# Attention with the probabilities stored keys first, and the row maxima found in a pass of their own

### What does this kernel compute?

```python
K = jnp.einsum('bpd,ihd->biph', x, W_K)      # x is the layernormed input; 16 heads of 64
Q = jnp.einsum('bpd,ihd->biph', x, W_Q)
V = jnp.einsum('bpd,ihd->biph', x, W_V)
scores = jnp.einsum('biph,biqh->biqp', K, Q)
scores = jnp.where(mask[None, None, :, :], scores, NEG_INF)   # causal
attn = jax.nn.softmax(scores / np.sqrt(d_head), axis=-1)
z = jnp.einsum('biph,biqp->biqh', V, attn)
out = jnp.einsum('bqf,df->bqd', z_flat, W_O)                  # x = x + out
```

### What does the change do?

Each pair of heads is now worked through in blocks of 512 queries, c. For each block a first pass, `peakscore`, makes scores of the high parts alone, with queries on the partitions, and VectorE reduces them to the maximum of each row, for both heads at once. `turn` multiplies these maxima by an identity so that they lie along a row, and ScalarE copies them out. `score` makes the tile again with 128 keys on the partitions and 512 queries along the row: four products of high and low parts and one that adds the negated maximum, each for two heads on 64 contraction rows each. ScalarE takes the exponential of both heads' banks in one instruction, GpSimd sets the masked part of a diagonal tile to zero, and `value` multiplies four such tiles in a row by the values, and by ones for the sums. The division by the sum comes once for each block, on its 512 outputs. The list scheduler is replaced by a fixed order; seven probability tiles can wait, and PSUM is three rings of two banks, one bank for the outputs and one for the sums.

The core of the diff; most of the lines that it takes away stand in the listing above and are left out:

```diff
+WAITING = 7
+RUN = 4
+AHEAD = 20
...
+    peaks = [(p, c, t, k) for p in range(PAIRS) for c in range(NC) for t in range(TPC) for k in range(c + 1)]
+    tiles = [(p, c, t) for p in range(PAIRS) for c in range(NC) for t in range(TPC * (c + 1))]
+    PER = len(tiles) // PAIRS
+    first_peak = {(p, c): peaks.index((p, c, 0, 0)) for p in range(PAIRS) for c in range(NC)}
+    first_tile = {(p, c): tiles.index((p, c, 0)) for p in range(PAIRS) for c in range(NC)}
+    pe, later = [], []
+    done = 0
+    def emit_peaks(upto):
+        nonlocal done
+        while done < min(upto, len(peaks)):
+            for (p, c), n in first_peak.items():
+                if p and n - 6 == done:
+                    pe.append(("project", p, c))
+                elif not p and max(n - 3, 0) == done:
+                    pe.append(("project", p, c))
+            pe.append(("peakscore",) + peaks[done])
+            done += 1
+    projected_v = set()
+    def emit_v(b):
+        for p in range(PAIRS):
+            for m in range(NC):
+                if (p, m) not in projected_v and first_tile[p, m] - 7 <= b:
+                    projected_v.add((p, m))
+                    pe.append(("vproject", p, m))
+    emit_peaks(TPC)
+    emit_v(0)
+    emit_peaks(2 * TPC)
+    pe.append(("turn", 0, 0))
+    turned = {(0, 0)}
+    runs = [tiles[i:i + RUN] for i in range(0, len(tiles), RUN)]
+    next_run = 0
+    for b, (p, c, t) in enumerate(tiles + [(None, None, None)] * 24):
+        emit_peaks(min(b + AHEAD, 2 * TPC + 2 * (b + 1)))
+        for q, d in first_peak:
+            if (q, d) not in turned and first_peak[q, d] + TPC * (d + 1) <= done:
+                turned.add((q, d))
+                later.append((b + 1, ("turn", q, d)))
+        if p is not None:
+            for due, it in [x for x in later if x[1] == ("turn", p, c)]:
+                later.remove((due, it))
+                pe.append(it)
+            pe.append(("score", p, c, t))
+        emit_v(b)
+        for due, it in [x for x in later if x[0] <= b]:
+            later.remove((due, it))
+            pe.append(it)
+        while next_run < len(runs) and RUN * (next_run + 1) + 1 <= b:
+            run = runs[next_run]
+            pe.append(("value",) + run[0])
+            next_run += 1
+            q, d, last = run[-1]
+            if last == TPC * (d + 1) - 1:
+                later += [(b + 2, ("spread", q, d)), (b + 6, ("out", q, d))]
...
-        ps = [ctx.enter_context(nc.psum_tensor(f"at_ps{i}", [P, BANK], F32)) for i in range(8)]
-        ring = ps[:RING]
-        turn_ps = ps[RING:RING + 2]
-        z_ps = ps[RING + 2][:, 0:2 * P]
+        ring = [ctx.enter_context(nc.psum_tensor(f"at_ring{i}", [P, 2, BANK], F32)) for i in range(RING)]
+        z_ps = ctx.enter_context(nc.psum_tensor("at_z", [P, BANK], F32))
+        l_ps = ctx.enter_context(nc.psum_tensor("at_l", [P, BANK], F32))
+        ps = [ring[i // 2][:, i % 2, :] for i in range(2 * RING)] + [z_ps[:, :], l_ps[:, :]]
 
...
+        k_hi, k_lo, q_hi, q_lo = ([sb(f"{n}{i}", [P, T], F32R) for i in range(2)] for n in ("k_hi", "k_lo", "q_hi", "q_lo"))
+        v = [sb(f"v{i}", [P, NT, P]) for i in range(2)]
+        probT = [sb(f"probT{i}", [P, 2, BANK]) for i in range(WAITING)]
...
+        nmax = sb("nmax", [P, 2, TPC, 2, NC])
+        peak = [sb(f"peak{i}", [P, TPC, P], F32R) for i in range(2)]
+        shift = [sb(f"shift{c}", [P, BANK], F32R) for c in range(NC)]
+        l_sb, share = sb("l_sb", [P, BANK]), sb("share", [P, BANK])
+        z_sb = [sb(f"z_sb{i}", [P, BANK]) for i in range(2)]
...
+                    kind, p, c = it[:3]
+                    if kind == "select":
+                        t = it[3]
+                        n, at = tile_no[p, c, t] % WAITING, skipped(c, t)
+                        pool.wait_ge(s_exp, count_of["act", "exp", p, c, t])
+                        tile = probT[n][:, :, at:at + P]
+                        pool.affine_select(out=tile, in_=tile, compare_op=ALU.is_ge, fill=0.0, base=0,
+                                           pattern=[[0, 2], [1, P]], channel_multiplier=-1).then_inc(s_select, 1)
+                    else:
+                        g = NC * p + c
+                        pool.wait_ge(s_share, g + 1)
+                        pool.wait_ge(s_z, g + 1)
+                        pool.tensor_tensor(z_sb[g % 2][:, :], z_sb[g % 2][:, :], share[:, :], ALU.mult).then_inc(s_zn, 1)
 
...
+                        _, _, _, t, k = it
+                        w = BANK if k < c else (t + 1) * P
+                        dve.wait_ge(s_peakscore, count_of["pe", "peakscore", p, c, t, k])
+                        dve.tensor_reduce(nmax[:, g % 2, t, :, k], ring[use_of["peakscore", p, c, t, k] % RING][:, :, 0:w], AX.X, ALU.max,
+                                          negate=True).then_inc(s_max, 1)
...
+                        at = peak[g % 2][:, :, :].rearrange("p t (h r) -> p t h r", r=DH)[:, :, :, 0]
+                        dve.tensor_reduce(at, nmax[:, g % 2, :, :, 0:c + 1], AX.X, ALU.min).then_inc(s_peak, 1)
...
+                        dve.reciprocal(share[:, :], ring[use_of["spread", p, c] % RING][:, 0, :]).then_inc(s_share, 1)
...
+                        act.wait_ge(s_score, count_of["pe", "score", p, c, t])
+                        if n >= WAITING:
+                            act.wait_ge(s_value, count_of[("pe", "value") + run_of[tile_at[n - WAITING]]])
+                        act.activation(probT[n % WAITING][:, :, at:BANK], ring[use_of["score", p, c, t] % RING][:, :, at:BANK],
+                                       ACT.Exp).then_inc(s_exp, 1)
...
+                    kind, p, c = it[:3]
+                    g = NC * p + c
+                    if kind != "value":
+                        free_banks(it)
+                        banks = ring[use_of[it] % RING]
+                    if kind == "peakscore":
+                        _, _, _, t, k = it
+                        w = BANK if k < c else (t + 1) * P
+                        pe.wait_ge(s_hi, count_of["act", "high", p, c])
+                        for h in range(2):
+                            last = pe.matmul(banks[:, h, 0:w], q_hi[p % 2][head(h), (TPC * c + t) * P:(TPC * c + t + 1) * P],
+                                             k_hi[p % 2][head(h), k * BANK:k * BANK + w], start=True, stop=k < c)
+                        if k == c:
+                            for i in range(2):
+                                for h in range(2):
+                                    last = pe.matmul(banks[:, h, w - P:w], pick[i][head(h), :], mask[i][head(h), :], start=False, stop=i == 1)
+                        last.then_inc(s_peakscore, 1)
                     elif kind == "turn":
+                        pe.wait_ge(s_peak, g + 1)
+                        for t in range(TPC):
+                            last = pe.matmul(banks[:, 0, t * P:(t + 1) * P], peak[g % 2][:, t, :], identr[:, :], start=True, stop=True)
+                        last.then_inc(s_turn, 1)
+                    elif kind == "score":
+                        t = it[3]
+                        at = skipped(c, t)
+                        queries = slice(c * BANK + at, (c + 1) * BANK)
+                        keys = slice(t * P, (t + 1) * P)
+                        pe.wait_ge(s_lo, count_of["dve", "low", p, c])
+                        pe.wait_ge(s_shift, g + 1)
+                        for a, b in ((k_hi, q_hi), (k_hi, q_lo), (k_lo, q_hi), (k_lo, q_lo)):
+                            for h in range(2):
+                                pe.matmul(banks[:, h, at:BANK], a[p % 2][head(h), keys], b[p % 2][head(h), queries], start=a is k_hi and b is q_hi, stop=False)
+                        for h in range(2):
+                            last = pe.matmul(banks[:, h, at:BANK], onesr[head(h), :], shift[c][head(h), at:BANK], start=False, stop=True)
+                        last.then_inc(s_score, 1)
                     elif kind == "value":
+                        t0 = it[3]
+                        tiles = range(t0, t0 + RUN)
+                        pe.wait_ge(s_exp, count_of["act", "exp", p, c, t0 + RUN - 1])
+                        pe.wait_ge(s_v, NC * p + (t0 + RUN - 1) // TPC + 1)
+                        if t0 + RUN > TPC * c:
+                            pe.wait_ge(s_select, count_of["pool", "select", p, c, t0 + RUN - 1])
+                        if t0 == 0 and g:
+                            pe.wait_ge(s_z, g)
+                        for t in tiles:
+                            at = skipped(c, t)
+                            for h in range(2):
+                                pe.matmul(z_ps[head(h), at:BANK], v[p % 2][:, t, head(h)], probT[tile_no[p, c, t] % WAITING][:, h, at:BANK],
+                                          start=t == 0, stop=t == TPC * (c + 1) - 1)
+                        for t in tiles:
+                            at = skipped(c, t)
+                            for h in range(2):
```

(223 more changed lines are left out.)

204 lines of the change are left out of this document (33 added, 171 removed).

### Where does the old version spend its time?

How to read it: one execution, slowest core, us unless ns; L and a number is a source line. 1 busy time by engine, 2 the same in 40 slices (tenths; PEclk the granted TensorE clock), 3 DMA queues, 4 the chain that set the end, 5 groups by cost and what they waited for, 6 DMA issues and landing times. The chain is left out here.

```text
span 1358.8 us, 24424 instructions
## 1 busy us (share of the span) xinstructions
PE 1173.5 (86%) x7936; PEld 855.3 (63%) x7936; DVE 957.3 (70%) x2108; ACT 794.6 (58%) x2192; POOL 829.2 (61%) x813
## 2 busy tenths in 40 slices
PE   5999999999999999999999999999973585885285
PEld 4666667676767767676676667676753582443285
DVE  5878677867776786878677777867743355998254
ACT  6777576767757775766677576766721342322053
POOL 0675668757866775887576768757852443552433
PEclk9899999999999999999999999999995796998588
DMA  4950200200020011002000200200000221000023
GB/s 124 125 141 16 48 1 1 52 12 1 1 63 1 1 32 32 1 1 63 1 1 8 57 1 1 50 14 1 1 1 17 57 61 32 1 0 1 29 60 98
DMA packets 52689, 41.18 MB, mean 30 GB/s; under 512 B 14177, under 2 KB 41442, under 8 KB 52578
## 3 DMA queue, kind: packets, MB, share of 16 engines
q1 hardware_dynamic: 50018, 34.50, 11.9%
q0 software_dynamic: 2560, 5.26, 1.2%
HBM read 13.49 MB, written 9.48 MB: 17 GB/s over the span
## 5 line engine op out<-in xcount | busy, mean ns | idle before, releaser
L325 POOL TENSOR_SCALAR at_prob<-at_prob,at_scale 128x512 f32<-128x512 f32 (+1 forms) x480 | 656.2, 1383 | 5.6
L353 DVE TENSOR_REDUCE at_nmax<-at_ps 128x1 f32<-128x512 f32 (+3 forms) x640 | 375.9, 603 | 154.1 <-PE at_ps L519 150.5
L434 ACT ACTIVATE at_prob<-at_ps,at_nmax 128x512 f32<-128x512 f32 (+3 forms) x640 | 393.1, 623 | 44.6 <-DVE at_nmax L353 43.7
L530 PE MATMUL at_ps<-ident,at_prob 128*128 128x128 f32 x2176 | 328.7, 275 | 23.4 <-DVE at_probT L376 19.1
L530 PEld LDWEIGHTS at_ps<-ident,at_prob 128*128 128x128 f32 x2176 | 255.7, 140 | 110.5 <-issue 52.6
L516 PE MATMUL at_ps<-at_k_st,at_q_parts 128*128 128x512 f32 (+3 forms) x640 | 285.1, 445 | 6.1 <-ACT at_prob L434 3.6
L448 ACT ACTIVATE at_probT<-at_ps 128x512 f32<-128x512 f32 (+1 forms) x288 | 165.1, 573 | 212.2 <-PE at_ps L530 188.0
L545 PE MATMUL at_ps<-at_probT,at_v 128*64 128x256 f32 (+1 forms) x2304 | 270.1, 374 | 12.3 <-DVE at_probT L376 12.3
L519 PE MATMUL at_ps<-at_k_st,at_q_parts 128*128 128x512 f32 (+3 forms) x640 | 253.1, 396 | 0.0
L376 DVE COPY at_probT<-at_ps 128x512 f32<-128x512 f32 (+1 forms) x288 | 189.0, 656 | 68.1 <-PE at_ps L530 64.7
L545 PEld LDWEIGHTS at_ps<-at_probT,at_v 128*64 128x64 f32 x2304 | 155.2, 136 | 107.1 <-issue 48.5
(11 more groups left out here) (189 smaller groups left out, 1364.1 us busy)
## 6 DMA issues: line engine op xcount, KB each, us to landing
at_q_parts<-at_q_parts SPq DMA_DIRECT2D x64, 256.0 KB, 3.5
f_xs<-slots_in SPq DMA_DIRECT2D x48, 64.5 KB
slots_in<-zeros SPq DMA_DIRECT2D x2, 1536.0 KB, 19.4
wall<-in_L_ffn_w_dram SPq DMA_DIRECT2D x1, 2048.0 KB, 19.8
wall<-in_L_ffn_w_dram SPq DMA_DIRECT2D x4, 512.0 KB, 6.1
f_got<-slots_out SPq DMA_DIRECT2D x8, 256.0 KB, 3.6
out_dram<-x SPq DMA_DIRECT2D x4, 256.0 KB, 2.4
slots_out<-f_ys,f_back POOLq DMA_INDIRECT x48
```

The source lines that it names most:

```text
L325: pool.tensor_scalar(cols, cols, scale[:, k, u, c:c + 1], None, ALU.mult).then_inc(s_fix["pool"], 1)
L353: dve.tensor_reduce(nmax[:, j % 2, u % 4, c:c + 1], bank, AX.X, ALU.max, negate=True).then_inc(s_max, 1)
L434: act.activation(prob[j % 2][u % 4][:, c * BANK:c * BANK + w], ring[use_of["score", p, u, c] % RING][:, 0:w], ACT.Exp, bias=nmax[:, j % 2, ...
L530: last = pe.transpose(turn_ps[h][:, b * P:(b + 1) * P], prob[j % 2][2 * i + h][:, t * P:(t + 1) * P], ident[:, :])
```

### How fast was the old version?

| | |
|---|---|
| time, median of 3 | 1363.31 us (1360.38 to 1364.28) |
| the profiled execution's own time | 1360.53 us |
| its span | 1358.8 us |
| TensorE (PE) busy | 1173.5 us, 86% |
| VectorE (DVE) busy | 957.3 us, 70% |
| ScalarE (ACT) busy | 794.6 us, 58% |
| GpSimd (POOL) busy | 829.2 us, 61% |

### What did the forecast say?

TensorE was taken to bound attention, with about 970 us at stake; its work would be about 795 us against 784, and fewer handovers would give about 45 us net: 1320 us, range 1225 to 1460.

### Faster or slower?

Slower: a run takes 17.7% more time than it did.

The changed kernel takes 1602.85 us (median of 4 runs, 1600.76 to 1606.7) against 1361.85 us of the kernel before on the same chip: a ratio of 1.1772, with a 95% interval of 1.174 to 1.1804, 241 us more. The profiled execution has a span of 1601.0 us. The other engines are relieved (VectorE 716.8 us busy instead of 957.3, ScalarE 503.0 instead of 794.6, GpSimd 241.0 instead of 829.2), and TensorE, which sets the time, is busy for longer and is granted its full clock for less of the time.

What follows compares the result with a forecast made beforehand.

Steps and rivals of the forecast that it cites:

- fewer handovers: On TensorE: about 800 pieces of work instead of 1380; the gain must come from this, about 45 us net expected.
- VectorE fits: Maxima on VectorE: an estimated 1.2 us for a double-width maximum, against 1.3 us of TensorE's work for a tile.
- some waits return: With three double banks, some waits come back; no size was given.
- The clock was taken as 1.00 throughout: TensorE, 200 to 400 us before the change: busy 193.62 of 200 us at the full clock; no loss was forecast.
- 795 us against 784: TensorE's work: scores and maxima 360, value products 255, sums 127, masks and spreads 55 us, against the three removed or kept.
- the heads' half-height products do not overlap, 1620 us: TensorE's score and maxima passes: six passes doubled add some 300 us; slower in all had a chance of 0.38.
- sums that overlap only in pairs, 1440 us: TensorE's sums: counted four at a time at 127 us; only pairs would give about 1440 us; no chance of its own.

### Why was the prediction wrong?

The forecast was 1320 us, 3 per cent faster, by fewer handovers on TensorE at about equal work. The kernel took 1602.85 us, and the main cause is a step that was never priced: **the reciprocal of 128x512 sums takes VectorE 3.36 us and holds a bank of the ring of three for all that time; TensorE needs the bank after 1.8 us or less, stands, and then runs at half its clock for a while.** With plain copies of the same shape in place of the 32 reciprocals the kernel took 1474.13 us: 129 of the 241 us. About 60 us of that were gaps and 60 the clock. With the row maxima cut to 64 keys besides, it took 1437.54 us, another 37; what is left, 77 us, is TensorE's own work, which the prediction had too small.

Point by point:

- *VectorE fits, since a double-width maximum of 1.2 us stands against 1.3 us of TensorE's work, and with three double banks some waits return.* The size was right (1222 ns), the conclusion failed, and the waits had no price. The comparison held for a mean tile only. VectorE was busy for just 45% of the span, and yet it was what TensorE waited for, because 3.36 us in one piece are longer than three double banks can bridge: the third piece of TensorE's work behind the one whose sums the reciprocal reads needs the same bank, and in the case shown TensorE reached it after 1.8 us and waited 1.64 us more. Such waits made 54 us. The kernel before had reciprocals too, but of 4 columns (at most 180 ns); the new shape had no row there and got no term.
- *The same reciprocals with more work between.* With the pass for the maxima left out and the reciprocals kept, two whole score tiles or more came before the bank was needed again; TensorE waited 13 us for the reciprocals instead of 54, and the kernel took 1303.86 us, faster than before the change. So neither the reciprocal nor the ring alone is the cause, but a reader that holds its bank for longer than TensorE takes to come round to it. That the maxima queue behind the reciprocal on VectorE counts for little: with copies for reciprocals the waits for a maximum only fell from 17 to 11 us. A fourth bank, or the reciprocal on another engine, was not tried.
- *The clock was taken as 1.00 throughout*, as it was before the change. After gaps of 1.6 to 2.0 us it fell to its lower level, and by the estimate above 66 us were lost in attention.
- *The work: 795 us against 784.* Mis-sized. With copies for reciprocals and maxima of 64 keys, so that almost nothing stalls, the terms measure 896 us (354 scores, 133 pass for the maxima with turning, 244 values, 165 sums and spreads) against 842 before. Five score products came to 354 us where 0.22 us each at mean width make 300, and the pass for the maxima to 133 where about 85 with its masks were counted; its turning, about 18 us, had no term. For the products, three things were missing: a pair of 512 columns takes 0.23 us, not 0.22; one of 128 still takes 0.11, where a quarter would be 0.06; and a pair next to a piece that uses another shape of the array takes 0.1 us more, some 33 us in that run. Projections, outputs and first transposes, taken as unchanged, grew from 115 to 135 us.
- *Fewer handovers would gain some 55 us* (45 net, and 11 of added work). The rate was not worked out: 80 us that were left for 1380 pieces make 34 us for 580 fewer. The gain is not to be seen either. With copies and short maxima TensorE's gaps in attention are 38 us against 44 before, its pieces and gaps together 1071 us against 1001, and the kernel took 1437.54 us, 77 us more than before the change.
- *One way to lose: the heads' half-height products do not overlap, 1620 us.* (Doubling the prediction's own 360 us would add 360 and give 1680.) The time of 1602.85 us came out near to it by coincidence; the mechanism is not the one. Two heads' products of 512 columns start 0.23 us after the last two. The Trainium skill, "TensorE: Matmul & The Clock Gate", in "Part 3: Packing small matmuls — row/col tiling", states that several matmuls placed on different tiles of the array, row strips among them, run at the same time, and the trace agrees. A total that fits a rival is no evidence for it; the starts of the instructions are.
- *The other way to lose: sums that overlap only in pairs, 1440 us.* That did not happen either. At full width, 16 matmul instructions of the sums take 1.85 us from start to start, about half of the 3.58 us of 16 of the value products, which run in pairs on column halves:

```profile
265.13 3.65 PE L491 MATMUL at_z<-at_probT,at_v 128*64 128x512 f32 x16
268.71 1.92 PE L497 MATMUL at_l<-at_probT,at_ones 128*32 128x512 f32 x16
270.56 0.50 PE L454 MATMUL at_ring<-at_k_hi,at_q_hi 64*128 64x512 f32 x2
```

### What carries over to other kernels?

When work moves to an engine with room to spare, list its longest single instruction, not its mean load, and compare it with the time that the buffers between it and the bottleneck can bridge, here the work between the first use of a bank and the next. A shape that the profile has no row for needs a price before the sum is closed. And a pass that only prepares another one (here maxima for a softmax) costs its own products, its handovers and the waits that it brings by taking a bank each time: without it, on these inputs, whose scores are small enough to need no shift, this design is 4 per cent faster than the kernel before.

### What did the runs show of the hardware?

TensorE's clock fell after gaps of about 2 us and less: after 1.64 and 0.58 us of idling close together, the stretch from 520 to 524 us was granted 0.62, and this recurred through attention (0.94 to 0.95 in each 200 us from 200 to 1200 us). With copies for the reciprocals it was 0.99 to 1.00 from 200 to 1000 us, although gaps of up to 2.0 us on other waits were left; what tells the two apart, the runs do not show.

Of a pair of products with 64 contraction rows, 512 columns took 0.23 us and the narrowest width of 128 columns still 0.11; whether the weight loads (about 183 ns each, overlapping) set that floor was not tried. Going over to another shape of the array cost 0.1 us: in the run with copies and short maxima, at the full clock, the 305 pairs of the score and maxima products that stood next to a piece of another shape took 0.11 us more on average than pairs of their width in the middle of a stream, and 142 pairs with new operands in the same shape 0.01 us more. What takes the 0.1 us was not tried.
